# Node stage of a graph layer: the result a round later, and x plus beta made by transfers

## The diff under test

`add_beta` goes from VectorE. In its place the sync engine copies `beta_b` four times into a slot of `x_beta` (`lay_beta`), and GpSimd issues a second transfer of the block's x from HBM that adds to that slot (`add_x`). `x_beta` and `resid` get four slots instead of two. On ScalarE both passes of squares stand earlier in the round, and `normalise` works on block t-4, a round after its shift. On VectorE `variances` stands where `add_beta` stood. The pipeline is one round longer, and six rounds instead of four stand ahead of the loop.

```diff
@@ -945,8 +945,8 @@
         rz = sb("rz", [P, 2, ROWS, RZ], F32)
         cand = sb("cand", [P, 2, ROWS, D], F32)
         new = sb("new", [P, 2, ROWS, D], F32)
-        x_beta = sb("x_beta", [P, 2, ROWS, D], F32)
-        resid = sb("resid", [P, 2, ROWS, D], F32)
+        x_beta = sb("x_beta", [P, 4, ROWS, D], F32)
+        resid = sb("resid", [P, 4, ROWS, D], F32)
         result = sb("result", [P, 2, ROWS, D], F32)
         squares = sb("squares", [P, 2, ROWS, D], F32)
         sum1 = sb("sum1", [P, 2, ROWS], F32)
@@ -963,10 +963,10 @@
         HALF = 2 * P
         turn_ps = psum("turn_ps", [P, KD, HALF])
 
-        rows_ps = psum("rows_ps", [P, 2, D])
+        rows_ps = psum("rows_ps", [P, 1, D])
         rz_ps = [psum("nrz_ps0", [P, 2, RZ]), psum("nrz_ps1", [P, 2, RZ])]
         h_ps = [psum("h_ps0", [P, 2, D]), psum("h_ps1", [P, 2, D])]
-        gamma_ps, beta_ps = rows_ps[:, 0], rows_ps[:, 1]
+        gamma_ps = rows_ps[:, 0]
 
         x_landed = [sem(f"x_landed{s}") for s in range(4)]
         g_landed = [sem(f"g_landed{s}") for s in range(4)]
@@ -985,7 +985,8 @@
         cand_set = sem("cand_set")
         diff_set = sem("diff_set")
         zdiff_set = sem("zdiff_set")
-        x_beta_set = sem("x_beta_set")
+        beta_laid = [sem(f"beta_laid{s}") for s in range(4)]
+        x_added = [sem(f"x_added{s}") for s in range(4)]
         new_set = sem("new_set")
         less1_set = sem("less1_set")
         scaled_set = sem("scaled_set")
@@ -1005,7 +1006,7 @@
             return peeled is None or 0 <= peeled - behind < blocks
 
         def steps(engine, step):
-            turns(engine, step, 4, blocks - 4, blocks + 3, UNROLL)
+            turns(engine, step, 6, blocks - 4, blocks + 4, UNROLL)
 
         block = ctx.enter_context(nc.Block())
 
@@ -1014,7 +1015,6 @@
             def load(t, parts):
                 if not t.below(4):
                     sp.wait_ge(diff_set, t.n - 3)
-                    sp.wait_ge(x_beta_set, t.n - 3)
                 sp.dma_start(x_in[0:parts, t.slot4], rows_of(x, t.n, parts)).then_inc(x_landed[t.slot4], 16)
                 if not t.below(4):
                     sp.wait_ge(pre_set, t.n - 3)
@@ -1024,14 +1024,24 @@
                 sp.wait_ge(result_set, t.n + 1)
                 sp.dma_start(rows_of(out, t.n, parts), result[0:parts, t.slot]).then_inc(stored[t.slot], 16)
 
+            def lay_beta(t):
+                if not t.below(4):
+                    sp.wait_ge(resid_set, t.n - 3)
+                sp.dma_start(x_beta[:, t.slot4], beta_b[:].unsqueeze(1).to_broadcast([P, ROWS, D])
+                             ).then_inc(beta_laid[t.slot4], 16)
+
             def step(t, peeled):
                 if peeled == 0:
                     load(t, P)
                     load(t.at(1), P)
+                    lay_beta(t)
+                    lay_beta(t.at(1))
                 if live(peeled, -2):
                     load(t.at(2), last_parts if peeled == blocks - 3 else P)
-                if live(peeled, 3):
-                    store(t.at(-3), last_parts if peeled == blocks + 2 else P)
+                if live(peeled, 4):
+                    store(t.at(-4), last_parts if peeled == blocks + 3 else P)
+                if live(peeled, -2):
+                    lay_beta(t.at(2))
 
             steps(sp, step)
             sp.wait_ge(stored[0], 16 * ((blocks + 1) // 2))
@@ -1053,15 +1063,25 @@
                 pool.wait_ge(diff_set, t.n + 1)
                 pool.tensor_tensor(new[:, t.slot], new[:, t.slot], rz[:, t.slot, :, D:], ALU.mult).then_inc(zdiff_set, 1)
 
+            def add_x(t, parts):
+
+                pool.wait_ge(beta_laid[t.slot4], 16 * (t.use4 + 1))
+                pool.dma_start(x_beta[0:parts, t.slot4], rows_of(x, t.n, parts), accum_op=ALU.add
+                               ).then_inc(x_added[t.slot4], 16)
+
             def root(t):
                 pool.wait_ge(var_set, t.n - 1)
                 pool.tensor_tensor(rstd[:, t.slot], var_eps[:, t.slot], minus_half[:], ALU.pow).then_inc(rstd_set, 1)
 
             def step(t, peeled):
+                if peeled == 0:
+                    add_x(t, P)
                 if live(peeled, 1):
                     difference(t.at(-1))
                     gate_difference(t.at(-1))
-                if peeled is None or peeled >= 2:
+                if live(peeled, -1):
+                    add_x(t.at(1), last_parts if peeled == blocks - 2 else P)
+                if peeled is None or 2 <= peeled < blocks + 3:
                     root(t)
 
             steps(pool, step)
@@ -1069,7 +1089,6 @@
         @block.scalar
         def _(act):
             act.copy(gamma_ps, gamma_b[:]).then_inc(rows_kept, 1)
-            act.copy(beta_ps, beta_b[:]).then_inc(rows_kept, 1)
 
             def high_x(t, h):
                 act.wait_ge(x_turned, 2 * t.n + h + 1)
@@ -1098,14 +1117,14 @@
 
             def square_result(t):
                 act.wait_ge(less2_set, t.n + 1)
-                squares_of(1, resid[:, t.slot], less2[:, t.slot], spread[:, t.at(3).slot, 1]).then_inc(squared2_set, 1)
+                squares_of(1, resid[:, t.slot4], less2[:, t.slot], spread[:, t.at(3).slot, 1]).then_inc(squared2_set, 1)
 
             def normalise(t):
                 act.wait_ge(shift_set, t.n + 1)
                 if not t.below(2):
                     act.wait_ge(stored[t.slot], 16 * t.use2)
                 for j in range(ROWS):
-                    ins = act.activation(result[:, t.slot, j], resid[:, t.slot, j], ACT.Identity,
+                    ins = act.activation(result[:, t.slot, j], resid[:, t.slot4, j], ACT.Identity,
                                          bias=shift[:, t.slot, j:j + 1], scale=rstd[:, t.at(3).slot, 1, j:j + 1])
                 ins.then_inc(result_set, 1)
 
@@ -1115,23 +1134,24 @@
                     high_x(t, 1)
                 if live(peeled, 1):
                     tanh(t.at(-1))
+                if peeled == 2:
+                    act.wait_ge(spread_clear, 1)
+                if peeled is None or 3 <= peeled < blocks + 3:
+                    act.wait_ge(var_set, t.n - 2)
+                if live(peeled, 2):
+                    square_state(t.at(-2))
                 if live(peeled, 0):
                     gates(t, 0)
                 if live(peeled, -1):
                     high_x(t.at(1), 0)
-                if peeled == 2:
-                    act.wait_ge(spread_clear, 1)
-                if peeled is None or peeled >= 3:
-                    act.wait_ge(var_set, t.n - 2)
-                if live(peeled, 2):
-                    square_state(t.at(-2))
+                if live(peeled, 3):
+                    square_result(t.at(-3))
                 if live(peeled, 0):
                     gates(t, 1)
                 if live(peeled, -1):
                     high_x(t.at(1), 1)
-                if live(peeled, 3):
-                    square_result(t.at(-3))
-                    normalise(t.at(-3))
+                if live(peeled, 4):
+                    normalise(t.at(-4))
 
             steps(act, step)
 
@@ -1184,7 +1204,7 @@
         def _(dve):
             dve.memset(spread[:], 1.0).then_inc(spread_clear, 1)
             dve.wait_ge(spread_clear, 1)
-            dve.wait_ge(rows_kept, 2)
+            dve.wait_ge(rows_kept, 1)
 
             def low_x(t, h):
                 dve.wait_ge(xt_hi_set, 2 * t.n + h + 1)
@@ -1211,10 +1231,6 @@
             def add_mean(t):
                 dve.wait_ge(rh_set, 2 * t.n + 2)
                 dve.tensor_tensor(cand[:, t.slot], cand[:, t.slot], g_in[:, t.slot4, :, RZ:G3], ALU.add).then_inc(pre_set, 1)
-
-            def add_beta(t):
-                dve.tensor_tensor(x_beta[:, t.slot], x_in[:, t.slot4],
-                                  beta_ps.unsqueeze(1).to_broadcast([P, ROWS, D]), ALU.add).then_inc(x_beta_set, 1)
 
             def update(t):
                 dve.wait_ge(zdiff_set, t.n + 1)
@@ -1228,20 +1244,20 @@
 
             def scale(t):
                 dve.wait_ge(less1_set, t.n + 1)
-                if not t.below(2):
-                    dve.wait_ge(result_set, t.n - 1)
+                if not t.below(4):
+                    dve.wait_ge(result_set, t.n - 3)
                 for j in range(ROWS):
-                    ins = dve.scalar_tensor_tensor(out=resid[:, t.slot, j], in0=new[:, t.slot, j],
+                    ins = dve.scalar_tensor_tensor(out=resid[:, t.slot4, j], in0=new[:, t.slot, j],
                                                    scalar=less1[:, t.slot, j:j + 1], in1=gamma_ps,
                                                    op0=ALU.add, op1=ALU.mult)
                 ins.then_inc(scaled_set, 1)
 
             def residual(t):
                 dve.wait_ge(scaled_set, t.n + 1)
-                dve.wait_ge(x_beta_set, t.n + 1)
+                dve.wait_ge(x_added[t.slot4], 16 * (t.use4 + 1))
                 for j in range(ROWS):
```

(12 more changed lines are left out.)

## The computation

```python
# 50000 nodes of 256 features, 25000 edges, float32
h = concatenate([x[src], x[dst]], -1)
msgs = silu(h @ W1.T + b1) @ W2.T + b2
agg = segment_sum(msgs, src) / (cnt + 1e-8)
gi = agg @ w_ih.T + b_ih
gh = x @ w_hh.T + b_hh                       # three parts: r, z, n
r = sigmoid(i_r + h_r)
z = sigmoid(i_z + h_z)
n = tanh(i_n + r * h_n)
x_new = (1 - z) * n + z * x
y = gamma * (x_new - mean(x_new)) / sqrt(var(x_new) + 1e-5) + beta
out = layernorm(x + y)
```

## Where the time went without the edit

| what | before |
|---|---|
| time, median of 3 runs | 2728.14 us (2724.2 to 2729.04) |
| profiled execution, its own time | 2727.07 us |
| span of the profile | 2725.3 us |
| busy in the stretch 2000 to 2500 us: TensorE | 403.43 us |
| VectorE | 448.68 us |
| ScalarE | 367.61 us |
| GpSimd | 238.56 us |
| DMA engines in this stretch | 51%, 192 GB/s |
| granted TensorE clock in this stretch | 0.90 |

### One profiled run, no edit

The page is one execution under the profiler, slowest core; times in us unless marked ns, Lnnn a source line. Parts: engine busy times, 40 slices in busy tenths (PEclk is TensorE's granted clock), DMA queues, the critical chain, the costliest instruction groups (busy, mean ns, idle before and its releaser), DMA issues.

```text
span 2725.3 us, 48214 instructions
## 1 busy us (share of the span) xinstructions
PE 2222.1 (82%) x13972; PEld 1910.9 (70%) x13972; DVE 2028.8 (74%) x5181; ACT 1414.7 (52%) x3399; POOL 1406.2 (52%) x950
## 2 busy tenths in 40 slices
PE   4567689999999999986487888878887878788873
PEld 2244478999899998976476776667676667666763
DVE  5977755566566656653288888888888888888896
ACT  1144433333333333331157777777777777777776
POOL 1022245777777777775234444444444444444444
PEclk9999989999999999997799888988898989898886
DMA  8999997777777777776645555555555555555552
GB/s 330 393 393 395 395 392 195 139 141 143 137 138 144 141 136 140 143 132 112 125 170 193 193 191 191 192 192 192 192 192 192 192 192 192 192 192 192 192 193 72
DMA packets 144901, 542.93 MB, mean 199 GB/s; under 512 B 16612, under 2 KB 18918, under 8 KB 132366
## 3 DMA queue, kind: packets, MB, share of 16 engines
q1 hardware_dynamic: 97826, 414.04, 40.1%
q0 software_dynamic: 47040, 128.49, 25.3%
HBM read 259.66 MB, written 282.80 MB: 199 GB/s over the span
## 4 chain that ended last, share of the span: by engine, by line
DVE 27%; issue 12%; ACT 10%; PE 1%; DVEq 1%; ACTq 0%; POOL 0%; DMA 0%; POOLq 0%
ACT squares L1091 7%; DVE resid L1243 6%; DVE rz L1204 5%; DVE new L1222 5%; DVE resid L1234 5%; DVE nxt_lo L1194 2%; ACT nxt_hi L1078 2%; DVE cand L1213 1%; DVE cand L1208 1%; DVE var_eps L1254 1%; DVE less L1227 1%; DVE shift L1258 1%; PE nrz_ps L1163 0%; PE h_ps L1164 0%; DVEq L1202 0%
## 5 line engine op out<-in xcount | busy, mean ns | idle before, releaser
L404 POOL DMA_INDIRECT xe<-in_x_dram,gidx x392 | 393.4, 1004 | 168.4 <-issue 144.6
L1050 POOL TENSOR_TENSOR new<-x_in,cand 128x1024 f32<-128x1024 f32 x98 | 232.6, 2373 | 429.4 <-ACT cand L1082 429.4
L416 POOL DMA_INDIRECT sums<-total,sidx x196 | 313.5, 1600 | 152.5 <-DMA sums<-total,sidx 58.1
L1147 PE MATMUL turn_ps<-ident,x_in 128*128 128x128 f32 x784 | 150.4, 324 | 274.7 <-DVE nxt_lo L1194 246.8
L1108 ACT ACTIVATE result<-resid,shift,rstd 128x256 f32<-128x256 f32 x392 | 203.9, 591 | 304.8 <-DVE shift L1258 304.8
L518 ACT ACTIVATE sig<-hid_ps 128x512 f32<-128x512 f32 x98 | 58.6, 598 | 548.3 <-PE hid_ps L680 548.3
L1163 PE MATMUL nrz_ps<-hh_hi,nxt_hi 128*128 128x512 f32 x784 | 332.1, 424 | 0.0
L1163 PE MATMUL nrz_ps<-hh_hi,nxt_lo 128*128 128x512 f32 x784 | 328.4, 419 | 0.0
L1163 PE MATMUL nrz_ps<-hh_lo,nxt_hi 128*128 128x512 f32 x784 | 326.2, 416 | 0.0
L1058 POOL TENSOR_TENSOR rstd<-var_eps,minus_half 128x8 f32<-128x8 f32 x99 | 172.5, 1742 | 291.0 <-DVE var_eps L1254 290.9
L1147 PEld LDWEIGHTS turn_ps<-ident,x_in 128*128 128x128 f32 x784 | 105.5, 164 | 309.3 <-DVE nxt_lo L1194 276.9
(11 more groups left out here) (177 smaller groups left out, 7071.6 us busy)
## 6 DMA issues: line engine op xcount, KB each, us to landing
sums<-fill SPq DMA_DIRECT2D x131, 1152.0 KB, 5.8
g_in<-sums SPq DMA_DIRECT2D x97, 1536.0 KB, 7.5
x_in<-in_x_dram SPq DMA_DIRECT2D x97, 512.0 KB, 3.6
out_dram<-result SPq DMA_DIRECT2D x97, 512.0 KB, 3.0
xe<-in_x_dram,gidx POOLq DMA_INDIRECT x392, 3.7
sums<-total,sidx POOLq DMA_INDIRECT x196, 6.0
g_in<-sums SPq DMA_DIRECT2D x1, 1008.0 KB
xe<-in_L_gnn_w_hh_dram SPq DMA_DIRECT2D x1, 768.0 KB, 5.7
```

Source lines behind the costliest of these rows:

```text
L404: pool.indirect_dma_start(out=xe[:, t.slot4, j, :], out_offset=None, in_=x[:, :], in_offset=bass.IndirectOffsetOnAxis(ap=gidx[:, t.slot4, ...
L416: pool.indirect_dma_start(out=sums[:, :], in_=total[:, t.total_slot, tile, :], in_offset=None, out_offset=bass.IndirectOffsetOnAxis(ap=sid ...
L1050: pool.tensor_tensor(new[:, t.slot], x_in[:, t.slot4], cand[:, t.slot], ALU.subtract).then_inc(diff_set, 1)
L1147: ins = pe.transpose(turn_ps[:, k, jj * P:(jj + 1) * P], x_in[:, t.slot4, 2 * h + jj, k * P:(k + 1) * P], ident[:])
```

## Forecast, written ahead of the run

VectorE was taken to set the pace at 13.54 us a round; about 1.3 us saved gives 12.25, or 127 us over 98 rounds, less some 10 us for delays: 2612 us, range 2585 to 2705.

## Measured

Slower: a run takes 7.2% more time than it did.

The changed kernel takes 2925.56 us (median of 4 runs, 2921.32 to 2926.22) against 2727.55 us before: 1.0724 times the time before, 95% interval 1.0706 to 1.0743, or 198 us more.

A forecast was written before the change was run, and what follows sets the result against it.

The forecast's parts named there:

- tanh can start as soon as the mean is added: ScalarE: no longer stopped for the shift (272.4 us over 87 rounds); its work of about 10 us a round still fits.
- I see no new wait on VectorE: VectorE, steady node stage: the new order was to add no wait, leaving 12.25 us a round instead of 13.54.
- the 1.3 us a round that it expected to gain: VectorE: var_eps's wait of 1.21 us and nearly all its own work leave the path; 127 us over 98 rounds.
- The gain: VectorE: earlier squares and var_eps moved into the second sigmoid's shadow bring a round from 13.54 to 12.25 us.
- The 13.54 us that the forecast started from: VectorE, steady node stage: one round, from the shift at 2000.63 to the next at 2014.17.
- Taking this addition off VectorE: VectorE: removing add_beta (1.21 us) alone brings little; VectorE would wait there for the same second sigmoid.
- the shadow of the second sigmoid: VectorE, before the reset at 2008.87: add_beta ran while the sigmoid, ending at 2008.84, was still awaited.
- The feared transfers: DMA engines: two added transfers of 0.52 MB a round make 11.2 to 12.6 us of work in 12.25.
- The strongest way to a slower end: GpSimd starts the root late, or transfers exceed 14 us a round; about 2777 us; chance of slower 0.12.

## Afterwards

### Why the prediction was wrong

- **Main cause.** Writing the result a round later (ScalarE's last step, normalise) freed ScalarE, so tanh began as soon as the mean was added, and GpSimd's two operations of 2.4 us, which follow tanh, began while VectorE was at its last steps: the residual, which adds x plus beta, and less2, minus the row means. These two stood still until GpSimd was done: the residual went from a mean of 479 to 891 ns, four times a round, less2 from 193 to 2228 ns, together 3.68 us a round. With one wait that keeps GpSimd back until less2 is done the same kernel took 2592.24 us in place of 2925.56, 333 us less. With normalise moved and nothing else of the change, the kernel before went from 2727.55 to 3048.91 us.
- **The step that failed.** The prediction wrote that tanh can start as soon as the mean is added, and then "I see no new wait on VectorE". It put the price of the earlier tanh at nothing and did not ask what GpSimd, which starts on it, would run beside. The forecast was right in that no new wait shows: VectorE's own instructions got longer, 3.68 us a round, against the 1.3 us a round that it expected to gain. In the kernel before, GpSimd's two operations ran from 2003.92 to 2008.77 us, next to VectorE instructions that all took one operand from PSUM; gamma and beta lie in PSUM there. The instructions with two SBUF operands came before and after. When the residual of the changed kernel read gamma from PSUM in place of x plus beta from SBUF (the output leaves x plus beta out then), its mean fell to 474 ns, although it still ran beside the same GpSimd operation, and the time fell to 2732.86 us, with only less2 left long.
- **The mechanism.** The Trainium skill, in "SBUF — State Buffer", section "Who interferes with whom", states that a VectorE instruction with two SBUF inputs contends with a GpSimd instruction that reads SBUF, and that a tensor_scalar can contend with GpSimd too, when its operands meet the conditions of a two-port mode. The same page's "Summary: rules for kernel authors" says that the second of the two to issue is blocked until the first is done. The traces agree for the residual (0.48 us against 2.65 where GpSimd started 0.03 us before it) and the other way round (GpSimd's subtraction 2.62 us where the residual had started 0.10 us before it, against 2.40). Less2, a tensor_scalar, also stood (2.23 against 0.17 us), but no run here shows in which mode it ran. The traces do not agree for GpSimd's root, a tensor_tensor of 128 x 8 elements: the update, with two SBUF inputs, took its 0.42 us beside it.
- **The gain was right.** It was forecast that var_eps, VectorE's step for both variances, moved to the empty place before the second reset, would save its wait for the squares, 1.21 us, and most of its own work: 12.25 us a round and 2612 us in all. That wait is gone from every trace with the new order. With the collision taken away by that one wait for GpSimd a round took a mean of 12.30 us (1500 to 2500 us) and the kernel 2592.24 us, 135 us under the 2727.55 us of the kernel before, where 116 were forecast. The 13.54 us that the forecast started from were of one round; one in four took 14.0, and the mean before was 13.66.
- **add_beta was right.** Taking this addition off VectorE was forecast to bring little, since it ran in the shadow of the second sigmoid. With the same wait for GpSimd the kernel took 2592.24 us with the transfers and 2596.08 us with x plus beta on VectorE, intervals overlapping.
- **The feared transfers.** The strongest way to a slower end was said to be the two transfers: GpSimd late with the root, or the DMA engines full. It ended slower, but not by this way: with both transfers undone and the new order kept the time was 2925.30 us, the same. The DMA engines did fill, 97% of the steady stretch in the kernel with the added wait, without a cost that shows: a round took 12.30 us there and 12.30 with the transfers undone.

### What to carry to other kernels

When a change frees an engine that was waiting, follow its successor to the instructions that it will now run beside, and look at where their operands lie: here a VectorE instruction with two SBUF inputs, and a small tensor_scalar, stood until a GpSimd tensor_tensor of 2.4 us was done, and one SBUF input fewer was enough to free the first. In the profile this shows as a longer mean of an unchanged instruction, not as a wait, so compare mean durations by line and form before looking for waits. A wait on the engine with slack can be the cure: here one line moved the time from 7% slower than before to 5% faster.

### What the runs showed that was not expected

- GpSimd's root, a tensor_tensor of 128 x 8 elements, did not hold VectorE up. In the kernel before it ran from 2011.63 to 2013.37 us, beside the update, whose inputs both lie in SBUF, and the update took 0.42 us each time, a mean of 419 ns as in the changed kernel, where the root had ended before it. A tensor_scalar as small as less2 (less1, minus the mean of the new state) took its 0.17 us there too:

```profile
2011.63 1.74 POOL L1058 TENSOR_TENSOR rstd<-var_eps,minus_half 128x8 f32<-128x8 f32 x1 [2.87 <-DVE var_eps L1254]
...
2011.81 0.42 DVE L1222 SCALAR_TENSOR_TENSOR new<-new,cand 128x256 f32<-128x256 f32 x1
...
2012.96 0.17 DVE L1227 TENSOR_SCALAR less<-sum 128x4 f32<-128x4 f32 x1
```

  So not every GpSimd tensor_tensor blocks for the time that the profile gives it; why this one does not, no run here shows.
- An issue of a transfer by GpSimd did not hold up a tensor_scalar: in the kernel with the added wait var_eps took 0.16 us at 2015.39, inside the issue from 2015.26 to 2016.19.
